# Row numbers cut by arithmetic, earlier bias loads, another load order and a fourth split pair in a CIN recommendation tower

**Profile.** One profiled execution on the slowest core, in us unless ns is written; L12 is line 12 of the kernel. 1 busy time (PEld: TensorE's weight loads), 2 busy tenths in 40 slices (PEclk: granted clock), 3 DMA queues, 4 the chain that ended last, 5 costly groups with the idle time before them and its releaser, 6 DMA issues.

```text
span 709.5 us, 6563 instructions
## 1 busy us (share of the span) xinstructions
PE 669.1 (94%) x1979; PEld 358.0 (50%) x1979; DVE 602.4 (85%) x346; ACT 206.7 (29%) x234; POOL 219.0 (31%) x143
## 2 busy tenths in 40 slices
PE   3595979999999999999999999999999999999997
PEld 3542544555545555555455555555554545454454
DVE  8763968998899889999899889988999899797480
ACT  1042213432232224222342224322422234223221
POOL 7567850028888300068788100000000000000000
PEclk9977999999999999999999999999999999999997
DMA  6679985996399828985599449973899269900000
GB/s 205 173 179 230 236 225 135 236 239 175 104 240 236 226 81 188 231 201 184 141 237 241 134 123 237 237 203 110 193 236 269 68 157 239 243 27 0 1 0 2
DMA packets 50501, 120.99 MB, mean 171 GB/s; under 512 B 11346, under 2 KB 22956, under 8 KB 50373
## 3 DMA queue, kind: packets, MB, share of 16 engines
q1 hardware_dynamic: 42951, 115.88, 65.2%
q10 hardware_dynamic: 3212, 3.77, 1.8%
q0 software_dynamic: 4320, 1.11, 1.6%
HBM read 118.17 MB, written 4.91 MB: 173 GB/s over the span
## 4 chain that ended last, share of the span: by engine, by line
PE 86%; DMA 5%; POOL 3%; issue 3%; DVE 2%; ACT 0%; SPq 0%; DVEq 0%
PE banks L995 81%; DMA x0b<-x_dram 4%; POOL emb L560 3%; DVE prod L897 1%; PE banks L1082 1%; PE banks L1076 1%; PE banks L952 1%; PE banks L1075 1%; DVE low L853 1%; DMA emb<-in_tbl_dram,ids_sb 1%; PE banks L966 1%; PE banks L961 0%; PE banks L1078 0%; DMA ids_sb<-in_ids_dram 0%; PE banks L1088 0%
## 5 line engine op out<-in xcount | busy, mean ns | idle before, releaser
L995 PE MATMUL banks<-prod,w_whole 128*128 128x512 f32 (+1 forms) x1056 | 472.5, 599 | 8.6 <-DVE prod L897 8.5
L897 DVE TENSOR_TENSOR prod<-x0rep,xk 128x2048 f32<-128x2048 f32 (+1 forms) x161 | 360.0, 2274 | 34.3 <-ACT xk L667 17.1
L995 PEld LDWEIGHTS banks<-prod,w_whole 128*128 128x128 f32 (+1 forms) x1056 | 202.0, 192 | 236.8 <-issue 228.5
L560 POOL DMA_INDIRECT emb<-in_tbl_dram,ids_sb x135 | 218.0, 1615 | 173.8 <-PE banks L952 122.3
L703 ACT ACTIVATE high<-prod 128x2048 fp32r<-128x2048 f32 x48 | 91.7, 1910 | 216.1 <-DVE prod L897 135.8
L853 DVE TENSOR_TENSOR low<-prod,high 128x2048 fp32r<-128x2048 f32 x48 | 109.9, 2289 | 28.9 <-ACT high L703 28.9
L995 PE MATMUL banks<-high,w_high 128*128 128x512 f32 x192 | 76.7, 480 | 0.4 <-ACT high L703 0.4
L667 ACT ACTIVATE xk<-banks,bias 64x512 f32<-64x512 f32 x64 | 43.6, 682 | 104.7 <-PE banks L995 88.3
L897 DVE TENSOR_TENSOR prod<-x0b,x0a 117x2048 f32<-117x2048 f32 (+1 forms) x28 | 56.6, 2021 | 9.2 <-DMA x0b<-x_dram 9.2
L995 PE MATMUL banks<-high,w_low 128*128 128x512 f32 x192 | 59.6, 392 | 0.0
L995 PE MATMUL banks<-low,w_high 128*128 128x512 f32 x192 | 52.5, 396 | 5.4 <-DVE low L853 5.4
(11 more groups left out here) (75 smaller groups left out, 185.8 us busy)
## 6 DMA issues: line engine op xcount, KB each, us to landing
x0rep<-x_dram SPq DMA_DIRECT2D x312, 256.0 KB, 9.8
x0b<-x_dram SPq DMA_DIRECT2D x49, 468.0 KB
x0a<-x_dram SPq DMA_DIRECT2D x7, 468.0 KB
emb<-in_tbl_dram,ids_sb POOLq DMA_INDIRECT x135
x_dram<-turned SPq DMA_DIRECT2D x12, 156.0 KB
w_whole<-in_L_rec_w_dram SPq DMA_DIRECT2D x4, 256.0 KB, 3.5
x0rep<-in_L_rec_w_dram SPq DMA_DIRECT2D x6, 128.0 KB, 3.5
w_cols<-in_L_rec_w_dram ACTq DMA_DIRECT2D x1, 760.5 KB
```

The source lines that it names most:

```text
L560: pool.indirect_dma_start(emb[:, f, :], None, tables[f], bass.IndirectOffsetOnAxis(ap=column(f), axis=0)).then_inc(s_gather, 16)
L897: dve.tensor_tensor(dst, in0, in1, ALU.mult).then_inc(s_prod, 1)
L995: mm = pe.matmul(z[l][:, cols], weights, data[:, cols], start=start, stop=stop)
```

**Old kernel.**

| what | before |
|---|---|
| time, median of 3 runs | 711.07 us (710.72 to 712.1) |
| the profiled execution: its time, its span | 711.34 us, 709.5 us |
| busy in the span: TensorE, VectorE, ScalarE, GpSimd | 669.1, 602.4, 206.7, 219.0 us |
| granted TensorE clock, mean | 0.978 |
| the chain that ended last: TensorE, DMA, GpSimd | 86%, 5%, 3% |
| subtractions for `low` of split pairs (VectorE, L853) | 48, 2289 ns each |
| rounding to `high` (ScalarE, L703) | 48, 1910 ns each |
| one round of the loop on the chain (132.54 to 285.84) | 153.3 us for two blocks |

**Reference program.**

```python
e = jnp.stack([tbl_f[ids[:, f]] for f in range(39)], axis=1)      # 512 x 39 x 16
x0, xk = e, e
for idx, (W, b) in enumerate([(w0, b0), (w1, b1), (w2, b2)]):
    z = relu(jnp.einsum('bhd,bkd,hks->bsd', x0, xk, W) + b[None, :, None])
    if idx != 2: xk = z[:, :64, :]; direct.append(z[:, 64:, :])
    else:        direct.append(z)
z = jnp.sum(jnp.concatenate(direct, axis=1), axis=-1)             # 512 x 256
h = relu(jnp.concatenate([z, dense_ctx], axis=1) @ W_top1 + b_top1)
y = relu(h @ W_top2 + b_top2) @ W_top3
```

**Change tried.** Layer 2 has four split pairs, (2,3), (6,7), (10,11) and (14,15), instead of three, (4,5), (10,11) and (14,15). The high and low parts of the small row numbers are computed by scaling and rounding (adding and subtracting `ROUND`), then one transpose, one matmul per table that spreads a row of high numbers over the partitions, and a comparison with the partition's number; the wide indicator operations (21 x 126 and 21 x 125 columns) go. The bias and the small MLP loads are issued before ScalarE's first copies instead of after the first product. In the prologue layer 1's last pair comes before the next block's layer 0, also in the loads. Some clearing moves behind other VectorE work, the spread identity is made on VectorE, and 56 idle transposes run instead of 24.

```diff
-SPLIT = {0: (), 1: ((4, 5), (10, 11), (14, 15)), 2: ((4, 5), (10, 11), (14, 15))}
+SPLIT = {0: (), 1: ((4, 5), (10, 11), (14, 15)), 2: ((2, 3), (6, 7), (10, 11), (14, 15))}
-IDLE_TURNS = 24
+ROUND = 1.5 * 2 ** 23
+IDLE_TURNS = 56
-    prologue = apart(layer(0, 0)) + apart(with_next(0))
+    prologue = apart(layer(0, 0)) + apart(layer(1, 0)) + layer(0, 1)[:AHEAD]
 # SyncE, loads of the prologue
             for g in GROUPS[1]:
-                if g == GROUPS[1][-1]:
-                    sp.wait_ge(s_dram, 2 * 16)
-                    sp.wait_ge(s_prod, run.products(run.find(0, 0)[-1]))
-                    load_x0a(1)
-                    for t in (0, 1):
-                        load_x0b(1, t)
...
                 for t in g:
                     load_x0rep(0, t)
-            for t in range(2, B_RING):
-                load_x0b(1, t)
+            sp.wait_ge(s_dram, 2 * 16)
+            sp.wait_ge(s_prod, run.products(run.find(0, 0)[-1]))
+            heads(1)
             rest_of_x0b(1, run, 1)
 # ScalarE
+            for l in range(3):
+                act.dma_start(bias[:, l:l + 1], cin_b[l].rearrange("(p o) -> p o", o=1)).then_inc(s_bias, 16)
...
+            copy_turns(0)
             for c in range(CH):
                 act.wait_ge(s_chosen, c + 1)
...
-            copy_turns(0)
             write_rows(0, s_dram_first)
...
-            act.wait_ge(s_prod, 1)
-            for l in range(3):
-                act.dma_start(bias[:, l:l + 1], cin_b[l].rearrange("(p o) -> p o", o=1)).then_inc(s_bias, 16)
 # VectorE
-            dve.tensor_tensor(reached, small_ids.unsqueeze(2).broadcast_to((P, N_S, HIGHS + 1)),
-                              steps.unsqueeze(1).broadcast_to((P, N_S, HIGHS + 1)), ALU.is_ge
-                              ).then_inc(s_numbers, 1)
-            dve.tensor_tensor(is_high, reached[:, :, 0:HIGHS], reached[:, :, 1:HIGHS + 1], ALU.subtract
-                              ).then_inc(s_numbers, 1)
-            dve.tensor_reduce(highs, reached[:, :, 1:HIGHS + 1], AX_X, ALU.add).then_inc(s_numbers, 1)
...
+            dve.tensor_scalar(scaled, small_ids, -(LOW - 1) / 2, 1.0 / LOW, ALU.add, ALU.mult).then_inc(s_numbers, 1)
+            dve.tensor_scalar(lows, scaled, ROUND, None, ALU.add).then_inc(s_numbers, 1)
+            dve.tensor_scalar(highs, lows, -ROUND, None, ALU.add).then_inc(s_numbers, 1)
...
+            dve.tensor_copy(high_rows, spare[1][0:N_S, 0:P]).then_inc(s_high_rows, 1)
...
-                dve.tensor_copy(high_t[:, part, :], bank.rearrange("p (f b) -> p f b", b=P)
-                                ).then_inc(s_high_copied, 1)
+                dve.tensor_scalar(high_t[:, part, :], bank.rearrange("p (f b) -> p f b", b=P),
+                                  row_number[0:HIGHS, :], None, ALU.is_equal).then_inc(s_high_copied, 1)
 # TensorE
-                    mm = pe.transpose(high_bank(i)[0:HIGHS, j * P:(j + 1) * P], is_high[:, f, :], ident[:])
+                    mm = pe.matmul(high_bank(i)[0:HIGHS, j * P:(j + 1) * P],
+                                   spread[0:N_S, f:f + 1].broadcast_to((N_S, HIGHS)), high_rows,
+                                   start=True, stop=True)
```

More of the change, by code:

```diff
@@ L247, in cin_tower @@
         sums = sb("sums", [P, 2, B])
-        dense_sb = sb("dense_sb", [P, BT, DENSE])
         wt3 = sb("wt3", [P, H2 // P])
@@ L271, in cin_tower @@
         W0_T = TILES[0] * S_OUT
-        parts = room((N_S * LOW * D, N_S * (HIGHS + 1), N_S * HIGHS, N_S * LOW, N_S, N_S, N_S, N_S * P), W0_T)
+        parts = room((N_S * LOW * D, N_S * LOW, N_S, N_S, N_S, N_S, N_S * P, BT * DENSE), W0_T)
         small_tables = next(parts).rearrange("p (f c) -> p f c", c=LOW * D)
-        reached = next(parts).rearrange("p (f j) -> p f j", j=HIGHS + 1)
-        is_high = next(parts).rearrange("p (f j) -> p f j", j=HIGHS)
         is_low = next(parts).rearrange("p (f j) -> p f j", j=LOW)
-        small_ids, highs, lows = next(parts), next(parts), next(parts)
+        small_ids, scaled, highs, lows = next(parts), next(parts), next(parts), next(parts)
         high_t = next(parts)[0:HIGHS, :].rearrange("p (f b) -> p f b", b=P)
+        dense_sb = next(parts).rearrange("p (t f) -> p t f", f=DENSE)
         picked = x0b[:].rearrange("p r c -> p (r c)")[:, 0:2 * PICKS * LOW * D].rearrange(
             "p (i f l d) -> p i f l d", i=2, f=PICKS, d=D)
-        steps = x0a[:, 0:HIGHS + 1]
-        lows_all = x0a[:, HIGHS + 1:HIGHS + 1 + LOW]
+        row_number = x0a[:, 0:1]
+        lows_all = x0a[:, 1:1 + LOW]
+        high_rows = high[0:N_S, 0, 0:P]
         banks = psum("banks", [P, 8 * BANK])
@@ L300, in cin_tower @@
         s_ident = sem("identity_made")
-        s_iota = sem("row_number_steps_made")
+        s_iota = sem("row_numbers_and_low_digits_listed")
         s_tables = [sem(f"small_tables{i}_loaded") for i in range(N_S // PICKS)]
@@ L304, in cin_tower @@
         s_numbers = sem("row_numbers_cut")
-        s_high_turned = sem("high_indicators_transposed")
-        s_high_copied = sem("high_indicators_copied")
+        s_high_turned = sem("high_numbers_transposed")
+        s_high_rows = sem("high_numbers_copied")
+        s_high_spread = sem("high_numbers_spread")
+        s_high_copied = sem("high_indicators_made")
         s_candidates = sem("candidates_made")
@@ L548, in _ @@
                                base=0, pattern=[[-1, P]], channel_multiplier=1).then_inc(s_ident, 1)
-            pool.iota(steps, [[LOW, HIGHS + 1]], base=0, channel_multiplier=0,
+            pool.iota(row_number, [[0, 1]], base=0, channel_multiplier=1,
                       allow_small_or_imprecise_dtypes=True).then_inc(s_iota, 1)
@@ L578, in _ @@
             act.dma_start(w0_rows[F:], cin_w[0][0:SHIFTS]).then_inc(s_wdram, 16)
[L580 to L586, removed]
+            act.wait_ge(s_spread, 5)
             columns = spread[0:LO_ROWS + F, :].bitcast(F32)
@@ L596, in _ @@
             pairs(0, 1, TILES[0], SH_PER, 1)
+            for l in range(3):
+                act.dma_start(bias[:, l:l + 1], cin_b[l].rearrange("(p o) -> p o", o=1)).then_inc(s_bias, 16)
+            for m in range(H1 // P):
+                act.dma_start(bias[:, 3 + m:4 + m],
+                              b_top1[m * P:(m + 1) * P].rearrange("(p o) -> p o", o=1)).then_inc(s_bias, 16)
+            for m in range(H2 // P):
+                act.dma_start(bias[:, 3 + H1 // P + m:4 + H1 // P + m],
+                              b_top2[m * P:(m + 1) * P].rearrange("(p o) -> p o", o=1)).then_inc(s_bias, 16)
+            act.dma_start(wt_dense, W_top1[2 * P:2 * P + DENSE, :]).then_inc(s_mlpw, 16)
+            for c in range(H2 // P):
+                act.dma_start(wt3[:, c:c + 1], W_top3[c * P:(c + 1) * P, :]).then_inc(s_mlpw, 16)
             def copy_x0t(r, before):
@@ L613, in copy_turns @@
                 for r, (i, dims, bank) in turns[n:n + CH]:
+                    act.wait_ge(s_x0cut, min(r + 1, CH))
                     act.wait_ge(s_turned, r + 1)
@@ L622, in write_rows @@
                                   ).then_inc(done, 16)
+            act.wait_ge(s_zero, 3)
             for c, (r, (i, dims, bank)) in enumerate(turns[0:CH]):
@@ L743, in _ @@
         def _(dve):
[L744 to L749, removed]
+            dve.memset(spread[:].bitcast(F32), 0.0).then_inc(s_spread, 1)
+            dve.wait_ge(s_ident, 2)
+            dve.wait_ge(s_spread, 1)
+            for first in (0, LO_ROWS):
+                rows = slice(first, first + F)
+                for i in range(2):
+                    dve.tensor_copy(spread[rows, i * F:(i + 1) * F], ident[rows, rows]).then_inc(s_spread, 1)
             dve.wait_ge(s_ids, 16)
@@ L754, in _ @@
             dve.wait_ge(s_ids_cast, len(runs_of_small))
-            dve.wait_ge(s_iota, 2)
-            dve.tensor_tensor(reached, small_ids.unsqueeze(2).broadcast_to((P, N_S, HIGHS + 1)),
-                              steps.unsqueeze(1).broadcast_to((P, N_S, HIGHS + 1)), ALU.is_ge
-                              ).then_inc(s_numbers, 1)
-            dve.wait_ge(s_numbers, 1)
-            dve.tensor_tensor(is_high, reached[:, :, 0:HIGHS], reached[:, :, 1:HIGHS + 1], ALU.subtract
-                              ).then_inc(s_numbers, 1)
-            dve.tensor_reduce(highs, reached[:, :, 1:HIGHS + 1], AX_X, ALU.add).then_inc(s_numbers, 1)
[L763 to L766, removed]
+            dve.tensor_scalar(scaled, small_ids, -(LOW - 1) / 2, 1.0 / LOW, ALU.add, ALU.mult).then_inc(s_numbers, 1)
+            dve.wait_ge(s_numbers, 1)
+            dve.tensor_scalar(lows, scaled, ROUND, None, ALU.add).then_inc(s_numbers, 1)
+            dve.wait_ge(s_numbers, 2)
+            dve.tensor_scalar(highs, lows, -ROUND, None, ALU.add).then_inc(s_numbers, 1)
+            dve.wait_ge(s_numbers, 3)
+            dve.tensor_scalar(scaled, highs, -float(LOW), None, ALU.mult).then_inc(s_numbers, 1)
+            dve.wait_ge(s_numbers, 4)
+            dve.tensor_tensor(lows, scaled, small_ids, ALU.add).then_inc(s_numbers, 1)
```

(26 more changed lines are left out.)

**Forecast.** TensorE sets the time in steady blocks, but the fourth pair makes VectorE late in layer 2. 711 + 13 (fourth pair) - 7.5 (beginning) = 716.5 us, shaded to 716, between 703 and 722; slower 0.67.

**After the run.** Run time went up by 1.1%.

| what | before | after |
|---|---|---|
| time, median (lowest to highest) | 710.89 us (708.78 to 712.1), 6 runs | 718.42 us (714.48 to 721.02), 6 runs |
| the profiled execution: its time, its span | 711.34, 709.5 us | 714.48, 712.7 us |
| busy in the span: TensorE, VectorE, ScalarE | 669.1, 602.4, 206.7 us | 677.0, 613.2, 222.1 us |
| VectorE's first product of layer 2, first block | 112.34 us | 104.30 us |
| one round of the loop (two blocks) | 153.30 us | 157.10 us |

The ratio is 1.0107, with a 95% interval of 1.0073 to 1.014: slower, as forecast.

The account below looks back on a forecast made before the run.

Parts of the forecast that it names:

- What bounds layer 2: Layer 2: VectorE has about 0.4 us slack; the fourth pair adds a 2.29 us subtraction there, saving TensorE about 0.7 us.
- The walk through layer 2: Layer 2, second block of a round: last subtraction about 2.8 us later, TensorE about 2.5 us; first blocks about 1.1 us.
- the tail's first block: First block after the loop: counted as 2.5 us of the some 13 us that the fourth pair costs.
- The last block: Final block, which waits for the MLP's ScalarE steps: the fourth pair costs about nothing there.
- The position of the pairs: Layer 2, pair (6,7) directly before the stack pair: shared rounded buffer makes ScalarE wait for TensorE, and VectorE for ScalarE.
- The beginning: Before the first block's layer 2: gain of 7.5 us, the loads' earlier start and better order around the last pair included.
- The last gather: Start of the kernel: without VectorE's large indicator operations the gathered rows come about 4.2 us earlier.
- the 2 us that it hoped for from the clock: Start of the kernel: a clock raised earlier gives perhaps 2 us more.
- The way to be faster: VectorE's lateness is absorbed, TensorE gains 8 x 0.7 us, about 698 us with the beginning; faster by over 0.2%: 0.25.

**Why the prediction was right.**

**What bounds layer 2.** The prediction said that VectorE, with 0.4 us of slack in a block's layer 2, becomes the limit when a fourth pair is split, because it gets one more subtraction of 2.29 us, while TensorE saves only about 0.7 us (an estimate from the matmuls' times before; no run shows it). This is the main cause of the outcome, and it is shown: the four pairs alone, put into the kernel before, took 725.01 us against 710.68, and with only the subtraction for one of them cut from 2.29 to 0.42 us, which leaves most of its columns out, the changed kernel took 705.2 us instead of 718.42. VectorE's busy share of the whole span rose only from 85% to 86%, which would have told nothing. The Trainium skill, "VectorE: DVE Perf Modes", section on the TRN2 errata, gives (N + 151) / 0.96 ns for an fp32 `tensor_tensor` add, 2291 ns for 2048 elements; the trace agrees for these subtractions, with a mean of 2288 ns.

**The size per block.** The walk through layer 2 gave VectorE's last subtraction 2.8 us later; the trace has 2.80 us. TensorE's end was put 2.5 us later in the second block of a round and 1.1 us in the first, where its transposes hide part: from VectorE's first product of one layer 2 to that of the next it is now 78.29 us instead of 75.67, and 78.84 instead of 77.63, so 2.6 and 1.2 us. The whole was forecast as 13 us and measured as 14.3 us. Three rounds make 3 x 3.8 = 11.4 us of it; the other 2.9 us are not seen in a block. The prediction counted 2.5 us for the tail's first block, but from VectorE's sum in its layer 2 to that of the last block the traces have 74.17 us before and 74.79 after, and before the change VectorE stood still there for 3.78 us. The last block was put at nothing: from that sum to the end it is 60.80 us before and 60.01 after.

**The position of the pairs.** The prediction also blamed pair (6,7) for lying directly before the stack pair (the one with the last tile), which shares its buffer: ScalarE was to wait there for TensorE, and VectorE for ScalarE. VectorE does wait, 0.61 us in the trace, but the reason was wrong: TensorE was done with the buffer at 203.86 us, and ScalarE, busy evacuating maps until 204.30, rounded the stack's product from 204.33. Nor does the wait set the time by itself: with (4,5) split instead of (6,7) it is gone and the kernel took 718.51 us, the same, with TensorE waiting 1.30 us at (4,5) instead. In the two placements tried the count of subtractions sets the time, and not their place.

**The beginning.** It was to gain 7.5 us, from earlier gathers and the better order of loads. With the old three pairs and everything else of the change the kernel took 703.92 us against 710.68, so 6.8 us; with the old load order put back into that kernel, 707.88 us, so the order gives about 4.0 us and the rest 2.9 us, roughly, since the intervals of these two kernels overlap. The prediction did not split its 7.5 us, so it said nothing on these shares; the 2 us that it hoped for from the clock were not tried by themselves. The gathers: before, one of 3.45 us ended 0.81 us after a VectorE instruction with two SBUF inputs that ran until 8.88 us, and after the change all of those around it take 0.94 us. The Trainium skill, "SBUF — State Buffer", section "SBUF: two separate sides", says that a VectorE instruction with two SBUF inputs can lock a port pair that it shares with GpSimd for its whole length, against a GpSimd operation that reads SBUF; the trace agrees, with 3.45 against 0.94 us for gathers that read their row numbers there. The last gather came 4.24 us earlier, as forecast, but the first transposes of its rows only 2.32 (31.09 against 33.41 us): TensorE's 56 idle transposes ran from 24.14 to 31.16 us, and those of real data began without a wait for data. Whether fewer idle ones would start them sooner was not tried.

**The time.** 711 + 13 - 7.5 = 716.5 us was forecast and shaded to 716; 710.89 + 14.3 - 6.8 = 718.4 us was measured. The pair's cost was a little small and the beginning's gain a little large; both errors go the same way, so the hit does not come from errors that cancel. The way to be faster that the prediction named, TensorE keeping the pace and gaining 0.7 us per block, did not happen: with four pairs TensorE waits for `high` and `low` in every round.

**What to carry to other kernels.**

Work that is moved from the busiest engine to others is priced in the stretch where it lands: count the other engine's instructions from its first possible start to the last one that is waited for, and compare with the slack there, not with its busy share over the whole span. A change made of several parts can hide a loss behind a gain: here the beginning alone would have made the kernel 6.8 us faster. When a wait looks like the cause, move what waits and keep the work; if the time stays, see in the trace whether another wait took its place, and take the work itself away in a run of its own, as the shortened subtraction did here.

**What the runs showed of the hardware.**

VectorE instructions with two SBUF inputs held the gathers on GpSimd: in the kernel before, beside one of 2.92 us a gather took 3.45 us, beside the next, of 2.89 us, 2.63 us, and beside a reduction of 2.88 us with one input only 0.94 us. Beside a product of 2.29 us that takes one of its two inputs from PSUM it was 0.94 us too.

TensorE's clock at the beginning went with what it did just before. The windows view from 35.4 to 43.5 us (TensorE's busy time first, the granted clock behind POOL's column) of the kernel before:

```profile
35.40:43.50 8.10, 7.26 (x23) 4.18 (x21) 3.62 (x4) 4.86 (x13) 5.06 (x6) 0.51 0.67 178
```

and after:

```profile
35.40:43.50 8.10, 5.96 (x18) 3.26 (x19) 4.65 (x3) 1.41 (x5) 6.02 (x7) 1.00 0.94 262
```

Before, TensorE had waited 4.01 us for the gathered rows, and then ran at 0.51, the level of 1.2 GHz; after, the real transposes followed the idle ones without a gap, and the clock here was 1.00, 2.4 GHz. It is not always so: the two kernels with three pairs and the new beginning, with the same transposes and no gap, show 0.79 in this window. Nor did it last: after a wait of 5.75 us for a product TensorE ran at 0.50 from 52.97 to 55.00 us in the changed kernel.

In the tail's first block VectorE stood still for 3.78 us in the kernel before, with no wait that the profile shows. With three pairs and the new beginning it stood still there for 3.19 us, and 3.44 with the old load order; the profile puts these two down to TensorE, which then waited 2.82 and 3.08 us for VectorE itself; with the four pairs alone the gap was 1.19 us, and in the three traces with four pairs and the new beginning there is none. What makes this gap was not found.
